# Another order of the work between the last norm and the scan loop

### What does this kernel compute?

```python
# block 0
x = x + attention0(layernorm(x))          # 16 heads of 8, rope, causal
x = x + attention(layernorm(x, ln1_w))    # 16 heads of 8, causal
x = x + moe_mlp(layernorm(x, ln2_w))      # 8 experts, 2 taken, gelu
# block 1: the scan
xz = einsum('bld,de->ble', layernorm(x), W_in); u, z = xz[..., :256], xz[..., 256:]
u = silu(sum(conv_w[:, k] * pad(u)[:, k:k + L] for k in range(4)) + conv_b)
dt_in, B, C = split(u @ W_x)
dt = softplus(dt_in @ W_dt + dt_bias)
h = exp(dt * A) * h + dt * B * u          # 16 states, along the sequence
y = (sum_n h * C + u * D) * silu(z)
x = x + layernorm(x) + y @ W_out
# block 1: 16 experts, 4 taken, clipped gate and up
```

### Which lines change?

It moves steps in the lists of TensorE, VectorE and ScalarE and, to match, the order of uses of the ring; no step is added or left out.

- VectorE: two maxima of sequence one ahead of the convolution; maxima 2 and 3 of sequence two ahead of the softplus, dt times u directly behind it; maxima 4 and 5 of sequence two and the second part of its split behind chunk 1 of the scan loop.
- TensorE: the first max passes between the projections; the spreads of the B and C rows between the max passes; the scores of sequence one ahead of the last max passes and the max turn of sequence two.
- ScalarE: the row copies earlier, the first part of sequence two's split behind the exponents 0 to 5.

```diff
@@ -176,8 +176,12 @@
     smax = [[("max", a, s, g) for g in range(6)] for s in range(NSEQ)]
     probs = [[("st", a, s, g) for g in range(H // 2)] for s in range(NSEQ)]
     vt = [[("vT", a, s, half) for half in range(2)] for s in range(NSEQ)]
-    return (up + smax[0] + smax[1][:2] + [("mT", a, 0)] + smax[1][2:] + [("mT", a, 1)]
-            + probs[0][:6] + [vt[0][0]] + probs[0][6:] + probs[1][:2] + [vt[0][1]] + probs[1][2:6]
+    mt = [("mT", a, s) for s in range(NSEQ)]
+    if a == 0:
+        first = smax[0] + smax[1][:2] + mt[:1] + smax[1][2:4] + probs[0][:6] + [vt[0][0]] + smax[1][4:] + mt[1:]
+    else:
+        first = smax[0] + smax[1][:2] + mt[:1] + smax[1][2:] + mt[1:] + probs[0][:6] + [vt[0][0]]
+    return (up + first + probs[0][6:] + probs[1][:2] + [vt[0][1]] + probs[1][2:6]
             + [vt[1][0]] + probs[1][6:] + [vt[1][1]])
 
 
@@ -768,31 +772,33 @@
                         front(v, 0)
 
                 back(nb_turn, "ynT", norm_b, 0)
+                front(max_pass, 0, 0, 0)
                 back(project_in, "u", 0)
+                front(max_pass, 0, 0, 1)
                 back(project_in, "z", DIN)
-                for g in range(4):
+                for g in (2, 3):
                     front(max_pass, 0, 0, g)
                 back(project_x)
                 for g in (4, 5):
                     front(max_pass, 0, 0, g)
                 back(project_dt)
-                for g in (0, 1):
-                    front(max_pass, 0, 1, g)
+                front(max_pass, 0, 1, 0)
+                back(spread_row, 0, 0)
+                front(max_pass, 0, 1, 1)
                 front(max_turn, 0, 0)
+                back(spread_row, 0, 1)
                 back(start_y)
-                for g in (2, 3):
-                    front(max_pass, 0, 1, g)
-                back(spread_row, 0, 0)
-                back(spread_row, 0, 1)
+                back(spread_row, 0, 2)
+                front(max_pass, 0, 1, 2)
+                back(spread_row, 0, 3)
+                front(max_pass, 0, 1, 3)
+                for g in range(6):
+                    front(attend, 0, 0, g)
+                    if g < 2:
+                        back(spread_row, 1, g)
                 for g in (4, 5):
                     front(max_pass, 0, 1, g)
                 front(max_turn, 0, 1)
-                back(spread_row, 0, 2)
-                back(spread_row, 0, 3)
-                for g in range(6):
-                    front(attend, 0, 0, g)
-                    if 1 <= g <= 2:
-                        back(spread_row, 1, g - 1)
 
                 for c, (g, d) in enumerate(chunks):
                     for row in ROWS_AT[c][:1]:
@@ -1282,29 +1288,33 @@
 
                 back(statistics_twice, dve_b, x2, st_b, mv_b, ve_b, var_b)
                 back(apply_twice, 0, dve_b, x2, xl, nb, mv_b, rstd_b, rstd_s_b, norm_b)
+                for g in (0, 1):
+                    front(maximum, 0, 0, g)
                 back(convolve)
-                for g in range(4):
+                for g in (2, 3, 4):
                     front(maximum, 0, 0, g)
                 back(split_bc)
-                for g in (4, 5):
-                    front(maximum, 0, 0, g)
+                front(maximum, 0, 0, 5)
                 back(softplus_x)
                 for g in (0, 1):
                     front(maximum, 0, 1, g)
                 back(softplus_w)
                 front(second_part, 0, 0)
+                for g in (2, 3):
+                    front(maximum, 0, 1, g)
                 back(softplus)
-                for g in (2, 3, 4, 5):
-                    front(maximum, 0, 1, g)
                 back(dt_u)
                 back(dt_b_u, 0)
-                front(second_part, 0, 1)
 
                 for c in range(len(chunks)):
                     if c + 1 < len(chunks):
                         back(dt_b_u, c + 1)
                     back(scan, c)
                     back(times_c, c)
+                    if c == 1:
+                        for g in (4, 5):
+                            front(maximum, 0, 1, g)
+                        front(second_part, 0, 1)
                     for s, half in normalised(SCORES_AT[c - 1] if c else [5]):
                         front(normalise, 0, s, half)
                     if c == OUT_AT:
@@ -1563,23 +1573,21 @@
                 back(silu_z)
                 back(split_bc)
                 back(softplus_exp)
+                back(row_copy, 0, 0)
                 front(first_part, 0, 0)
+                back(row_copy, 0, 1)
                 back(softplus_ln)
-                back(row_copy, 0, 0)
-                back(row_copy, 0, 1)
-                back(decays, 0, 0)
-                front(first_part, 0, 1)
                 back(row_copy, 0, 2)
                 back(row_copy, 0, 3)
+                back(decays, 0, 0)
+                front(exponent, 0, 0, 0)
+                back(row_copy, 1, 0)
                 back(decays, 0, 1)
-                front(exponent, 0, 0, 0)
                 front(exponent, 0, 0, 1)
-                back(row_copy, 1, 0)
-                front(exponent, 0, 0, 2)
                 back(row_copy, 1, 1)
-                front(exponent, 0, 0, 3)
-                front(exponent, 0, 0, 4)
-                front(exponent, 0, 0, 5)
+                for g in range(2, 6):
+                    front(exponent, 0, 0, g)
+                front(first_part, 0, 1)
 
                 for c, (g, d) in enumerate(chunks):
                     if 1 <= c < len(chunks) - 1:
```

### What does the profiler show before the change?

How to read it: one execution, slowest core, us unless ns; L and a number is a source line. 1 busy time by engine, 2 the same in 40 slices (tenths; PEclk the granted TensorE clock), 3 DMA queues, 4 the chain that set the end, 5 groups by cost and what they waited for, 6 DMA issues and landing times.

```text
span 5031.0 us, 67750 instructions
## 1 busy us (share of the span) xinstructions
PE 3834.2 (76%) x23040; PEld 2502.7 (50%) x23040; DVE 3439.6 (68%) x5985; ACT 2091.8 (42%) x3715; POOL 599.1 (12%) x452
## 2 busy tenths in 40 slices
PE   3587778787787887778777787877778877787866
PEld 2354546455463554536455463554536545464534
DVE  2267686776868667686676867667686676867767
ACT  0243444533345343354433445343453533445343
POOL 0001102011020100202011020110202011020101
PEclk7788888887888888888888888878888888888888
DMA  4111110112121021220112211021210212211100
GB/s 90 29 32 29 31 31 17 23 25 34 29 32 29 4 34 29 32 31 7 29 30 32 31 28 23 14 34 29 32 31 4 32 29 32 31 19 21 23 2 3
DMA packets 82081, 135.90 MB, mean 27 GB/s; under 512 B 14202, under 2 KB 75794, under 8 KB 76946
## 3 DMA queue, kind: packets, MB, share of 16 engines
q1 hardware_dynamic: 81684, 130.87, 16.3%
HBM read 87.83 MB, written 42.99 MB: 26 GB/s over the span
## 4 chain that ended last, share of the span: by engine, by line
PE 52%; DVE 20%; issue 18%; ACT 6%; POOL 2%; DMA 1%; SPq 1%; DVEq 0%; POOLq 0%; ACTq 0%
PE ps_bc L705 8%; PE ps_am L570 5%; PE ps_bb L751 5%; DVE sb_hst L1141 5%; PE ps_sc L520 3%; DVE sb_mx L973 2%; PE ps_bc L727 2%; PE ps_sc L518 2%; PE ps_bc L729 2%; PE ps_bc L728 2%; PE ps_sc L545 2%; PE ps_am L572 2%; PE ps_bb L681 2%; DVE sb_dbu L1167 2%; DVE sb_hst L1150 2%
## 5 line engine op out<-in xcount | busy, mean ns | idle before, releaser
L705 PE MATMUL ps_bc<-sb_hst,sb_ident 128*128 128x512 f32 x1024 | 608.6, 725 | 243.7 <-DVE sb_hst L1150 243.7
L1141 DVE TENSOR_TENSOR_SCAN sb_hst<-sb_da,sb_dbu 128x1024 f32<-128x1024 f32 x256 | 598.3, 2337 | 5.0 <-ACT sb_da L1508 2.9
L973 DVE TENSOR_REDUCE sb_mx<-ps_sc 128x4 f32<-128x1024 f32 (+1 forms) x384 | 459.3, 1220 | 194.3 <-PE ps_sc L520 191.7
L518 PE MATMUL ps_sc<-sb_mask_qk,sb_identb 128*128 128x128 bf16 x2048 | 408.4, 260 | 195.9 <-DVE sb_mx L973 109.9
L1410 ACT ACTIVATE sb_tmp<-ps_sc 128x768 f32<-128x768 f32 x512 | 411.6, 811 | 310.7 <-PE ps_sc L551 305.5
L1657 POOL TENSOR_TENSOR sb_nb_acc<-sb_nb_acc,sb_brow 128x512 f32<-128x512 f32 x256 | 335.2, 1309 | 1241.2 <-ACT sb_brow L1542 1241.2
L705 PEld LDWEIGHTS ps_bc<-sb_hst,sb_ident 128*128 128x128 f32 x1024 | 208.9, 220 | 482.9 <-DVE sb_hst L1150 323.6
L520 PE MATMUL ps_sc<-sb_ks,sb_qs 72*128 72x256 bf16 (+1 forms) x2048 | 422.6, 296 | 0.0
L751 PE MATMUL ps_bb<-sb_down,sb_hst 128*128 128x128 f32 x2048 | 306.0, 295 | 119.0 <-DVE sb_hst L1233 106.3
L1508 ACT ACTIVATE sb_da<-sb_dt,sb_decay 128x510 f32<-128x510 f32 x512 | 338.8, 712 | 113.3 <-DVE sb_hst L1141 113.1
L518 PEld LDWEIGHTS ps_sc<-sb_mask_qk,sb_identb 128*128 128x128 bf16 x2048 | 242.9, 120 | 274.6 <-DVE sb_mx L973 146.0
(11 more groups left out here) (220 smaller groups left out, 7546.1 us busy)
## 6 DMA issues: line engine op xcount, KB each, us to landing
part_scratch<-sb_parts SPq DMA_DIRECT2D x288, 128.0 KB, 2.4
sb_qs<-part_scratch SPq DMA_DIRECT2D x128, 256.0 KB
sb_ks<-part_scratch SPq DMA_DIRECT2D x128, 256.0 KB
sb_xin<-in_x SPq DMA_DIRECT2D x16, 256.0 KB, 3.0
sb_qs<-part_scratch SPq DMA_DIRECT2D x32, 128.0 KB
sb_ks<-part_scratch SPq DMA_DIRECT2D x32, 128.0 KB
out_y<-sb_nb_acc SPq DMA_DIRECT2D x16, 256.0 KB, 2.4
sb_da<-in_w SPq DMA_DIRECT2D x1, 1024.0 KB
```

What stands on the lines that cost most here:

```text
L518: mm(dst[:, (j + 1) * n - P:(j + 1) * n], identb[:, :], mask_qk[:, :], start=True, stop=False, skip_group_check=True)
L705: last = mm(bc.buf("y")[:, d * T:(d + 1) * T], ident[:, :], hsr.buf(use)[:, j * T:(j + 1) * T], start=False, stop=(g == NCH - 1 and j == 1))
L973: V.tensor_reduce(mx[:, 2 * s + qt, h0:h0 + 2 * T // n], sc.buf(use).rearrange("p (h k) -> p h k", k=n), AX.X, ALU.max, negate=True).then_ ...
L1141: V.tensor_tensor_scan(hsr.buf(use), dar.buf(use), dbr.buf(use), 0.0, ALU.mult, ALU.add)\
```

### How fast was the old version?

| | |
|---|---|
| time, median of 3 runs | 5033.48 us (5032.8 to 5035.5) |
| the profiled execution's own time | 5032.79 us |
| its span | 5031.0 us |
| TensorE matmuls busy | 3834.2 us (76%) |
| VectorE busy | 3439.6 us (68%) |
| ScalarE busy | 2091.8 us (42%) |
| mean granted clock of TensorE | 0.833 |
| chain that ended last | TensorE 52%, VectorE 20%, issue 18%, ScalarE 6% |

### What did the forecast say?

Hand-overs, not engine totals or a transfer, were taken to set the pace. Scan 2's 8.6 us loss less 2.3 gives about 6.3 us a turn, about 95 us over fifteen turns: 5128 us, 8 times in 10 between 5065 and 5175.

### Faster or slower?

The edit cost 1.1% of the run time.

The changed kernel takes 5089.72 us (median of 4 runs, 5088.42 to 5091.28), the kernel before 5034.42 us in the same rounds: a ratio of 1.011, 95% interval 1.0093 to 1.0128, so 55 us slower. A turn with both halves took 303.79 us and now takes 307.19 us (median from norm to norm), 3.40 us more.

A forecast was written before the change was run, and what follows sets the result against it.

The forecast's parts named there:

- The main cause: TensorE's max turn of sequence two needs maxima done after chunk 1's product, delaying scan 2 to 9.8 us behind it.
- The size of the circle: Between chunk 1's product and scan 2: 9.8 us instead of 1.2, 8.6 us more.
- turn and split: Sequence two's max turn and split, between its last maxima and scores 6 and 7: about 1.2 us, an estimate.
- two rounds of scores and values: Scores 6 and 7 with their values, behind max turn and split: about 1.4 us each.
- projection and softplus some 2 us sooner: Ahead of the scans: two maxima go into VectorE's 5.96 us idle, projection and softplus should start some 2 us sooner.
- the first scan about where it was: Start of the scan loop: two maxima ahead of softplus wait for TensorE's start of y, so no real shift expected.
- the first values turn 2.3 us earlier: Sequence one's scores no longer queue behind sequence two's last maxima, so its first values turn comes 2.3 us earlier (estimate).
- The step that failed: Whole turn: 8.6 us lost at scan 2 less 2.3 gained, about 6.3 us a turn; fifteen turns, about 95 us.
- The other side: Prelude: TensorE's higher clock saves 11.2 us against 8.6, time near 4994 us; faster by over 0.2%: 0.09.
- the 6.67 us that VectorE waits for the first values turn: Between last norm and first scans: this wait vanishes if TensorE stays at its higher clock and scores come early.
- another 4.5 us of projections: Prelude, in the faster case: faster projections save 4.5 us beside the 6.67 us wait, 11.2 us together.

### Why was the prediction right in its direction and its range, and too large in its size?

I forecast 5128 us, between 5065 and 5175 us, and slower with a chance of 0.86; 5089.72 us was measured.

**The main cause, as forecast.** The last two maxima of sequence two were moved behind chunk 1 of VectorE's list, while their max turn stayed ahead of scores 6 and 7 on TensorE, and with it ahead of the decays of chunk 2 on ScalarE, for which VectorE's scan 2 waits: a circle through three lists. Scan 2 then follows chunk 1's product after 11.25 us instead of 1.17 us. With that part alone on the kernel before, the time was 5090.14 us, as much as with the whole change; with that part alone taken out of the changed kernel it was 5041.47 us, against 5034.42 us before and 5089.72 us with the whole change. The changed kernel also does the first max pass ahead of the projection and the second between its two halves, TensorE waits for a transfer ahead of the first, and the chain that ended last puts 9% down to transfers; with these two passes and their maxima put back behind projection and convolution the time stayed at 5091.92 us, so that wait is not the cause.

It is the late maxima that cost, and not only their way through the decays. With TensorE and ScalarE doing scores 6 and 7 ahead of the max turn, scan 2 came 4.6 us sooner in the turn, but the kernel took 5112.39 us: TensorE then waited 5.01 us for the same maxima ahead of the first scores of sequence two.

**The size of the circle.** The prediction made 8.6 us more between chunk 1's product and scan 2 out of rows; it measured 10.1 us more. It put turn and split at 1.2 us and two rounds of scores and values at 1.4 us each, 4.0 us; from the end of the maxima to the end of the second probabilities it took 5.68 us. The 1.4 us fit a stretch at a granted clock of 1.00; here the probabilities of scores 6 and 7 came 2.53 us apart. TensorE had been idle 5.76 us ahead of the max turn, and its first values behind it took 1.07 us (four matmuls) where the same four took 0.63 us just before the idle. The granted clock was 1.00 before and 0.50 behind: the lower of its two levels, 1.2 against 2.4 GHz. With scores 6 and 7 ahead of the max turn, again at 1.00, the probabilities came 1.38 us apart. The Trainium skill's page "TensorE: Matmul & The Clock Gate", Part 1, says that "the default state is throttled, and activity releases the throttle"; by that rule a list that waits loses twice, and the 1.07 and 0.63 us agree.

**What comes sooner.** I had projection and softplus some 2 us sooner. The convolution started 1.4 us later, 13.58 us behind the norm: it now stands behind two max passes on TensorE and two maxima on VectorE (with these alone put back it was 12.11 us); softplus started 0.9 us sooner, and its last step came 4.0 us later, behind the two maxima moved ahead of it. I had the first scan about where it was; it came 1.05 us sooner in the turn, because no maxima stand between softplus and scan any more. I put the first values turn 2.3 us earlier, as the scores of sequence one no longer queue behind the last maxima of sequence two; it came 1.3 us earlier. TensorE did issue the scores early, but ScalarE's first exponent stands behind the decays of chunk 0, which wait for dt, and its second behind a row copy and the decays of chunk 1; TensorE stood idle 6.47 us with two score tiles done, and its first values, 1.08 us for four matmuls, ran at the lower clock as they had before. With the late maxima alone, on the kernel before, it was 0.7 us; there, too, the exponents stand behind both decays and the first values took 1.08 us.

**The step that failed: what scan 2 loses, the turn loses.** The prediction took 8.6 less 2.3, 6.3 us, for the loss of a turn, fifteen times. At scan 2 the loss was 8.76 us, more than that; at the end of the turn it was 3.40 us. Between the two, 1.25 us came back by the end of the scans and 4.10 us in the experts, in instructions that the change left alone. The last sum into y takes 1.98 instead of 3.78 us, the projection behind it 2.05 instead of 3.39 us, and the granted clock from y to the next norm is 0.88 instead of 0.85. That a delay in the scan loop is not passed on one for one is shown by one more VectorE reduction of 1.21 us in it: it made the kernel before 47 us faster and the changed kernel 78 us slower. So the time lay in the range partly by luck: 2.5 us too little at scan 2 and 5.4 us given back behind it, which the prediction did not see, partly made up for each other.

**The other side.** As the strongest way to a faster kernel I named a higher clock in the prelude, which would take away the 6.67 us that VectorE waits for the first values turn and another 4.5 us of projections (a figure that came from no row). The wait stayed, at 6.41 us. A higher clock did come, with 4.10 us less from y to the next norm, but behind the scans; ahead of scan 2 it was lower than before, 0.72 against 0.76.

**What stays open.** Where TensorE's clock falls within a turn was not held fixed in any run, so how many of the 55 us the late maxima would cost at an equal clock is not known, only that each of the four other kernels with these maxima behind chunk 1 took 5090 us or more, and that all without them took 5041.47 us or less. That some of the loss is the 2.8 us of VectorE work now inside the scan loop was not tested by itself. The additional reduction also writes a buffer of its own, which moves the buffers allocated behind it; that this changes nothing is assumed. Why the whole change, the late maxima alone, and the change with the first max passes put back all end at a turn of 307.2 us, though their first scans lie up to 3.9 us apart in the turn, is not explained either. The turns settle on a few lengths, 300.38, 303.79 and 307.20 us, which stand 3.41 us apart; the loss of a turn, 3.40 us, is as long as one such step.

### What carries over to other kernels?

When a step is moved later in one engine's list, follow the lists of the others from its consumer on: whatever stands behind that consumer, however unrelated, is moved as well, here the decays of a chunk behind the maxima of another sequence. A share of a chain is not a price: the transfer wait that took 9% of it could be removed without any gain. In a loop where TensorE keeps changing between its clocks, a saving or a delay of a few microseconds can come out with another size, or with the other sign, in stages that were not touched; so test a cause by undoing it and by doing it alone, read the turn in pieces, and look at single turns beside their median.

### What did the runs show of the hardware?

One more reduction of 1.21 us a turn made a kernel 47 us faster, ratio 0.9909. With it the wait ahead of the product y fell from 3.96 us to 2.16 us, and the turn from 303.79 to 300.38 us. Three kernels whose first scans stand at 44.55, 46.57 and 48.41 us behind the norm all had turns of 307.2 us in the median, to within 0.02 us. I had not expected a loop of some four thousand instructions a turn, in the lists of several engines, to settle on the same length so closely. One program can also have turns of several lengths: with the last maxima put back in the changed kernel, single turns of one execution took 300.4, 303.8 and 307.2 us. That TensorE's changes of clock do it fits the rows at either clock, but was not tested by itself.
